# Reordering probability scaling, a row normalisation and the last statistics in the last stage of a decoder block

### What does this kernel compute?

```python
x = x + xattn(_layernorm(x), ctx, mask, ...)      # scores, softmax over 64 keys, values, Wo
x = x + ffn(_layernorm(x), Wg, We, be)            # third norm, then routing

# ffn, h = normalised rows, n = 4096 tokens, 8 experts, cap = 512
probs = softmax(h @ Wg, axis=1)
best = argmax(probs, axis=1)
mask = one_hot(best, 8); gate = sum(probs * mask, axis=1)
locations = cumsum(mask, axis=0) - 1.0            # running count of tokens per expert
mask = mask * (locations < cap)
out = gate * (h @ We + be) for the tokens kept, else 0
```

### Which lines change?

Three moves in the lists of the last stage; no operation is added, removed or resized. On GpSimd the scaling of subtile s's probabilities comes ahead of the factors of the third norm of p. On ScalarE the normalisation of a ROWS7 subtile comes ahead of the third norm's normalisation of p, not at the end of the step. On VectorE the statistics of subtile p = 30 come behind the routing of w; those of p = 31 stay ahead of it.

```diff
@@ b_act
                                    accum_out=den[:, :]).then_inc(den_done, 1)
+                q = s - ROWS7_AT - SUBS
+                if 0 <= q < SUBS:
+                    normalise_x(act, ROWS7, x7, q)
                 if real(p):
                     q = p % 2
                     act.wait_ge(nb3_done, p + 1)
...
                 if w == BY_DMA:
                     rows3_hi(BY_DMA + 1)
-                q = s - ROWS7_AT - SUBS
-                if 0 <= q < SUBS:
-                    normalise_x(act, ROWS7, x7, q)
@@ b_pool
                     pool.tensor_tensor(r, r, gbe[:, :], ALU.add).then_inc(yb_done, 1)
+                if real(s):
+                    pool.wait_ge(rw_done, s + 1)
+                    pool.tensor_tensor(ex[:, s % 4, :, :], ex[:, s % 4, :, :],
+                                       rw[:, s % 2, :].unsqueeze(2).to_broadcast([P, HEADS, KEYS]),
+                                       ALU.mult).then_inc(pr_done, 1)
                 if real(p):
                     q = p % 2
                     pool.wait_ge(va3_done, p + 1)
...
                         .then_inc(nb3_done, 1)
-                if real(s):
-                    pool.wait_ge(rw_done, s + 1)
-                    pool.tensor_tensor(ex[:, s % 4, :, :], ex[:, s % 4, :, :],
-                                       rw[:, s % 2, :].unsqueeze(2).to_broadcast([P, HEADS, KEYS]),
-                                       ALU.mult).then_inc(pr_done, 1)
@@ b_dve
-                if real(p) and p >= BY_DMA:
+                if p == NSUB - 1:
                     rows3_stats(p)
...
-                if real(p) and p < BY_DMA:
+                if real(p) and p < NSUB - 1:
                     rows3_stats(p)
```

### What does the profiler show before the change?

The page is one execution under the profiler, slowest core; times in us unless marked ns, Lnnn a source line. Parts: engine busy times, 40 slices in busy tenths (PEclk is TensorE's granted clock), DMA queues, the critical chain, the costliest instruction groups (busy, mean ns, idle before and its releaser), DMA issues. The chain is left out here.

```text
span 1290.8 us, 20161 instructions
## 1 busy us (share of the span) xinstructions
PE 1251.7 (97%) x6852; PEld 638.0 (49%) x6852; DVE 779.0 (60%) x1864; ACT 593.1 (46%) x1440; POOL 535.1 (41%) x509
## 2 busy tenths in 40 slices
PE   5999999999999999999999999999999899999997
PEld 1455455445545543554554455455454355445553
DVE  5866358535735752563585366358566677767776
ACT  5643244315324431542353253244347566667664
POOL 1424314513432450343144134324403478778774
PEclk8999999999999999999999999999999899999999
DMA  9700112103011210302121030114130344454332
GB/s 339 243 10 2 33 49 83 33 33 68 31 33 50 82 34 34 66 33 33 50 82 32 35 73 26 33 50 112 69 131 1 91 124 119 111 143 117 93 83 66
DMA packets 128004, 94.55 MB, mean 73 GB/s; under 512 B 105888, under 2 KB 106656, under 8 KB 123936
## 3 DMA queue, kind: packets, MB, share of 16 engines
q1 hardware_dynamic: 127040, 93.18, 25.4%
q10 hardware_dynamic: 864, 0.08, 0.0%
HBM read 44.48 MB, written 24.12 MB: 53 GB/s over the span
## 5 line engine op out<-in xcount | busy, mean ns | idle before, releaser
L70 PE MATMUL bank<-xT,in_w 128*128 128x512 f16 x512 | 194.9, 381 | 4.0 <-DVE work L925 2.6
L71 PE MATMUL bank<-xT,in_w 128*128 128x512 f16 x512 | 194.7, 380 | 0.0
L72 PE MATMUL bank<-xT,in_w 128*128 128x512 f16 x512 | 194.5, 380 | 0.0
L203 POOL TENSOR_TENSOR xn<-xn 128x512 f16<-128x512 f32 x60 | 69.3, 1160 | 159.2 <-ACT xn L199 159.2
L1105 POOL TENSOR_TENSOR hsum<-hsum,hh 128x512 f32<-128x512 f32 x48 | 61.1, 1272 | 164.6 <-DVE hh L960 164.6
L830 ACT ACTIVATE work<-bank 128x512 f16<-128x512 f32 x64 | 37.3, 582 | 161.0 <-PE bank L72 161.0
L852 ACT ACTIVATE hT<-hh 128x512 f16<-128x512 f32 x64 | 40.3, 630 | 142.6 <-DVE hh L960 142.6
L964 DVE SCALAR_TENSOR_TENSOR hT<-hh,hT 128x512 f16<-128x512 f32 x64 | 73.8, 1153 | 44.5 <-ACT hT L852 44.5
L70 PE MATMUL bank<-hT,conv_fc_w 128*128 128x512 f16 x256 | 97.0, 379 | 0.0
L71 PE MATMUL bank<-hT,conv_fc_w 128*128 128x512 f16 x256 | 97.0, 379 | 0.0
L72 PE MATMUL bank<-hT,conv_fc_w 128*128 128x512 f16 x256 | 97.0, 379 | 0.0
(11 more groups left out here) (264 smaller groups left out, 3166.5 us busy)
## 6 DMA issues: line engine op xcount, KB each, us to landing
xs<-in_x_dram SPq DMA_DIRECT2D x8, 1024.0 KB, 5.7
x_scratch<-xs SPq DMA_DIRECT2D x8, 1024.0 KB, 3.9
out_dram<-xs SPq DMA_DIRECT2D x32, 256.0 KB, 2.3
x2t_scratch<-mT SPq DMA_DIRECT2D x7, 1024.0 KB, 3.9
xs<-x_scratch SPq DMA_DIRECT2D x24, 256.0 KB, 3.1
xT<-x2t_scratch SPq DMA_DIRECT2D x4, 1024.0 KB, 5.2
x2T_odd<-x2t_scratch SPq DMA_DIRECT2D x3, 1024.0 KB, 5.4
stage<-in_fc_wT_dram SPq DMA_DIRECT2D x2, 1024.0 KB, 9.5
```

The lines of the kernel that those rows point to most:

```text
L70: pe.matmul(out, l_hi, r_hi, start=start and n == 0, stop=False)
L71: pe.matmul(out, l_hi, r_lo, start=False, stop=False)
L72: mm = pe.matmul(out, l_lo, r_hi, start=False, stop=stop and n == last)
L203: eng.tensor_tensor(xhl[:, s % 2, 1, :], xf[:, s % 2, :], xhl[:, s % 2, 0, :], ALU.subtract)\
```

### How fast was the old version?

| what | us |
|---|---|
| median of 3 runs | 1290.57 (1290.56 to 1291.93) |
| profiled execution, its own time | 1292.91 |
| its span in the trace | 1290.8 |
| TensorE busy | 1251.7 (97%) |
| VectorE (DVE), ScalarE (ACT), GpSimd (POOL) busy | 779.0, 593.1, 535.1 |
| TensorE idle until GpSimd's scaled probabilities (L1468), 960 us to the end | 9.2 in 7 times, longest 4.4 |
| TensorE idle until VectorE's expert choice (L1573), 960 us to the end | 1.8 in 2 times, longest 1.5 |
| starts of the probability transposes (L1263) on TensorE | 1009.94, 1020.17, 1031.00, ... 1065.24, 1073.80, 1082.36, 1090.92, 1100.00, 1109.46, 1118.92, 1128.38, 1137.85, 1146.46 |

### What did the forecast say?

TensorE was taken to bound the last stage, so only its waits could be given back: 4.1 + 3.9 + 1.1 = 9.1 us, hence 1290.57 - 9.1 = 1281.5 us, range 1279.0 to 1285.0.

### Faster or slower?

Faster: a run takes 0.63% less time than it did.

The changed kernel takes 1283.07 us (median of 5 runs, 1282.55 to 1286.57) against 1291.13 us (5 runs, 1290.56 to 1292.92) before: a ratio of 0.9937, 95% interval 0.9925 to 0.9948, or 8.06 us less.

What follows compares the result with a forecast made beforehand.

Steps and rivals of the forecast that it cites:

- the middle: Six last-stage steps normalising the last block, 1090.92 to 1146.46: they return nearly to 8.56 us each, gaining 3.9 us.
- the start: Start of the last stage: scaling first removes TensorE's 4.39 us idle, a later wait follows; gain 4.1 us.
- the tail: End of the last stage: with routing before statistics the expert choice comes 1.1 us sooner; gain 1.1 us.
- the way to the slower side: Moved normalisation awaits its buffers' transposes, delaying third norm 1.4 us in four steps; start's wait only moves; 1293.5 us; slower 0.02.
- The plain steps: Last-stage steps of 8.56 us from one transpose to the next: they show no wait and stay unchanged.

### Why was the prediction right in direction and range, and which terms were off?

The forecast was 1281.5 us, 9.1 us under the kernel before, with a range of 1279.0 to 1285.0. Measured were 1283.07 us and 8.06 us less. The total is nearer than its largest miss, because the terms erred both ways: the middle gave 1.8 us less than forecast, the start 0.6 and the tail 0.2 more. The main cause is that GpSimd scales the probabilities ahead of the third norm's factors. With that move alone in the kernel before, the last stage shrank by 6.83 us (ratio of the whole times 0.9944, interval 0.9926 to 0.9962); with the whole change but that move there was no gain at all (1.0001, interval 0.9991 to 1.0011). TensorE's waits for the scaled probabilities fell from 9.2 us to none.

**The start: forecast 4.1 us, measured 4.66.** The forecast took away the idle 4.39 us before the transposes of subtile 3 and said that TensorE would meet a later wait, at the counting product, held by ScalarE's unchanged chain; how 4.1 comes out of that it did not say. The wait at the count came, but cost only 0.3 us (0.51 us from the matmul ahead of it, where 0.215 is usual). The large one stood where the forecast saw none: 2.77 us at those same transposes, for the bank that VectorE frees late, and then 0.55 us for a transfer. The idle time removed was also larger than the forecast counted: 1.72 us before the transposes of subtile 2 and 4.39 before subtile 3, 6.11 in all, less 2.77 + 0.55 new, is 2.79 us. The rest is the clock, which the forecast left out. So the size came out near by luck: 3.3 us of waits were left out on one side, 1.7 us of idle time and 2.1 us of clock on the other. Before the change, these rows followed the 4.39 us of idle time (timeline of TensorE, kernel before):

```profile
1021.08 0.63 PE L70 MATMUL bank<-conv_fc_w,prT 128*128 128x512 f16 x1
1021.50 0.63 PE L71 MATMUL bank<-conv_fc_w,prT 128*128 128x512 f16 x1
...
1024.49 0.50 PE L72 MATMUL bank<-conv_fc_w,prT 128*128 128x512 f16 x1
```

and in stretches of the same trace (the column before the last two is the granted clock):

```profile
1018.00:1020.00 2.00, 0.00 (x0) 0.00 (x0) 1.49 (x4) 0.81 (x1) 1.63 (x3) 0.50 0.87 154
...
1021.00:1024.00 3.00, 3.00 (x9) 1.07 (x8) 0.69 (x1) 2.68 (x14) 2.67 (x3) 0.50 1.00 404
```

The granted clock had fallen to 0.50, 1.2 GHz, while TensorE idled. The eight distances from 1021.08 to 1024.49 are 3.41 us, or 0.426 each; at full clock (2.4 GHz) they are 0.215, so 1.7 us were lost. The group of four transposes, 0.91 us to the next matmul instead of 0.60, lost 0.3 more, and the last distance before full speed, 0.34 us, another 0.1. After the change the clock was 1.00 throughout, and 2.79 + 2.1 - 0.3 for the count = 4.6 us agrees with the 4.66 measured. The Trainium skill, "TensorE: Matmul & The Clock Gate", section "Part 1: The HAM clock gate", knows just these two levels and gives 426.7 and 215.7 ns from one 512-column matmul to the next; this trace agrees with 426 and 215.

**The middle: forecast 3.9 us, measured 2.14.** The step that failed is the claim that the last block's normalisation fits into ScalarE's idle time before the third norm. It does for the first two of its four subtiles. The third and fourth need the buffers from which the first two are still being transposed by DMA, and SyncE issues those transposes in the very step in which the buffer is wanted, behind the third norm's own. Behind that wait of 3.36 and 3.71 us stood the third norm, and the second time TensorE lost 1.84 us at the expert count: five steps took 8.56 to 8.60 us, the sixth 10.56. This was the way to the slower side that the forecast described, at 1.4 us in each of four steps; it came in two, and cost 2.0 us in all. (The 1293.5 us given for it do not follow from the terms beside it: 1290.57 + 4 x 1.4 - 1.1 for the tail is 1295.1.) Two kernels show it as the cause. With a second pair of buffers and no other edit, the six steps took 51.36 us instead of 53.40, which is 8.56 us each. With only the first two subtiles normalised early, they took 51.59. As built, ScalarE's move gained next to nothing: with GpSimd's move alone the middle was already at 53.57 us. There two of the six steps still took 9.47 us, in a loop through ScalarE, and the others 8.56 to 8.95.

**The tail: forecast 1.1 us, measured 1.26.** Right in mechanism. The expert choice no longer stands behind 1.1 us of statistics, and TensorE's wait for it fell from 1.54 to 0.35 us. With GpSimd's move alone, the tail's order left as before, TensorE waited the full 1.54 us again and the tail shrank by 0.15 us; with everything but GpSimd's move it shrank by 1.32. Subtile 30's later factors cost nothing, by a hair: its normalisation runs from 1263.44 to 1264.26, and the transposes that need it start at 1264.32, when the value product ends.

**The plain steps: forecast no change, measured none.** Subtiles 4 to 11 and 17 to 31 took 59.92 and 119.84 us before and after.

### What carries over to other kernels?

Where an in-order engine does a short job that others wait for behind one whose input comes later, swap them: here GpSimd's 1.04 us of scaling, whose input was ready 2.3 us before it ran in the middle and 4.6 us at the start, was worth 6.83 us of the 8.06. Before an operation is moved into an engine's idle time, list all its waits, those on the release of its buffers too, and look for when they are met in the new place. An early operation that finds its buffer busy holds everything behind it, and here both more buffers and a move of only those subtiles that wait for none cured it.

### What did the runs show of the hardware?

- An idle stretch of TensorE can cost more than its length. After 4.39 us idle the matmuls ran at 1.2 GHz for some 4 us and lost 2.1 us more. Nor is this the same in each execution: after waits of 2.77 and 2.73 us at the same place the clock stayed at 1.00 in three traces, and in a fourth, after 2.72 us, it stood at 0.50 from 1018 to 1021 us, and the step was 10.40 us instead of 9.72 to 9.75.
- The power operation of GpSimd on 128x1 took 0.55 or 0.56 us in 28 of 32 subtiles, also where VectorE's L1535 (128x512, one input from a PSUM bank) began 0.16 us before it, and 0.93 us in the four in which VectorE's subtraction L203 (128x512, float16 out) began 0.16 us before it. The cause was not tested.
- The first probability transposes started between 991.46 and 993.94 us in six traces, with nothing changed ahead of them. The two latest, 993.93 and 993.94, are those in which the granted clock was 0.97 from 480 to 540 us; the other four had 1.00 there and started by 992.26. A spread of 2.5 us in an untouched part is larger than some of the effects judged here, which is why stretches were compared and not spans.
